# A graph-attention kernel whose sums rotate over four pairs of PSUM banks in place of three fixed ones

### What is the reference?

```python
xt  = einsum('ni,hio->hno', x, W)
src = einsum('hnf,hf->hn', xt, a[:, :64])
dst = einsum('hnf,hf->hn', xt, a[:, 64:])
e   = leaky_relu(src[:, :, None] + dst[:, None, :], 0.2)
att = softmax(where(adj > 0, e, -inf), axis=2)
h   = einsum('hij,hjf->hif', att, xt).transpose(1, 0, 2).reshape(n, 256)
out = layernorm(x + h)
```

### What was edited?

`acc` takes all eight banks, and `tp` becomes a view of the last two. Part i of pass p lies in pair (3p + i) mod 4, so that part 0 of the next pass takes the pair that the old pass did not use, and its parts 1 and 2 the pairs of the old parts 0 and 1. The waits of TensorE at the start of a part are set back by one part accordingly, and pass 1 waits for the last transposes to be read from `tp`.

```diff
-        acc = ctx.enter_context(nc.psum_tensor("acc", [P, 6, 512], fp32))
-        tp = ctx.enter_context(nc.psum_tensor("tp", [P, 2, CW], fp32))
+        acc = ctx.enter_context(nc.psum_tensor("acc", [P, 8, 512], fp32))
...
-        def slot(t, cd):
+        tp = acc[:, 6:8, :]
+
+        def pair(p, part):
+            return (3 * p + part) % 4 * 2
+
+        def slot(p, t, cd):
             q = t * 2 + cd
-            return (q // 3, (q % 3) * 2 * VO) if q < 12 else (q // 2 - 2, (q % 2) * 2 * VO)
+            k, o = (q // 3, (q % 3) * 2 * VO) if q < 12 else (q // 2 - 2, (q % 2) * 2 * VO)
+            return pair(p, k // 2) + k % 2, o
...
-        def acc_part(part, half):
+        def acc_part(p, part, half):
             q0, q1 = PARTS[part]
             n = (q1 - q0) // 2
-            v = acc[:, 2 * part:2 * part + 2, 0:n * 2 * VO].rearrange("p k (s n) -> p k s n", s=n)
+            k = pair(p, part)
+            v = acc[:, k:k + 2, 0:n * 2 * VO].rearrange("p k (s n) -> p k s n", s=n)
             return v[:, :, :, half * VO:(half + 1) * VO]
...
-                    k, o = slot(t, cd)
+                    k, o = slot(p, t, cd)
...
+                if p == 1 and g == 0:
+                    pe.wait_ge(kept, UN)
                 if g in (0, NG - 1):
                     pe.wait_ge(neg_done, p * NG + g + 5)
                     pe.sem_inc(pe_passed, 1)
 
                     for t in range(T):
                         if g == 0 and t in (0, 3, 6):
-                            pe.wait_ge(u_done, 3 * p + PART_OF_ROWS[t] + 1)
+                            pe.wait_ge(u_done, 3 * p + PART_OF_ROWS[t])
                             pe.sem_inc(pe_passed, 1)
```

More of the change, by code:

```diff
@@ L574, in low @@
                     act.wait_ge(added, p + 1)
-                nc.scalar.activation(u_part(part), acc_part(part, 1), ACT.Copy, scale=1.0 / LOW).then_inc(low_done, 1)
+                nc.scalar.activation(u_part(part), acc_part(p, part, 1), ACT.Copy, scale=1.0 / LOW).then_inc(low_done, 1)
             def normalise(c, n, ts):
@@ L768, in high @@
                 dve.wait_ge(low_done, 3 * p + part + 1)
-                nc.vector.tensor_tensor(out=u_part(part), in0=u_part(part), in1=acc_part(part, 0), op=ALU.add).then_inc(u_done, 1)
+                nc.vector.tensor_tensor(out=u_part(part), in0=u_part(part), in1=acc_part(p, part, 0), op=ALU.add).then_inc(u_done, 1)
             def inverse(p):
```

### Where does the old version spend its time?

One profiled execution on the slowest core, in us unless ns is written; L12 is line 12 of the kernel. 1 busy time (PEld: TensorE's weight loads), 2 busy tenths in 40 slices (PEclk: granted clock), 3 DMA queues, 4 the chain that ended last, 5 costly groups with the idle time before them and its releaser, 6 DMA issues.

```text
span 2092.8 us, 74808 instructions
## 1 busy us (share of the span) xinstructions
PE 1979.7 (95%) x33296; PEld 1948.9 (93%) x33296; DVE 1979.0 (95%) x2185; ACT 1957.5 (94%) x1983; POOL 135.1 (6%) x179
## 2 busy tenths in 40 slices
PE   7668999999999999999999999999999999999997
PEld 5567999999999999999999999999999999999997
DVE  3998999999999999999999999999999999999887
ACT  4477999999999999999999999999999999999995
POOL 0210000000020001000010001000010001001000
PEclk9889999999999999999999999999999999999998
DMA  8999999888988988889888988889888898734211
GB/s 294 331 372 379 294 279 275 256 239 246 245 242 242 278 245 234 240 243 281 244 239 238 283 233 241 247 236 280 243 241 242 261 239 230 225 90 124 85 52 42
DMA packets 289935, 498.59 MB, mean 238 GB/s; under 512 B 133008, under 2 KB 142224, under 8 KB 289616
## 3 DMA queue, kind: packets, MB, share of 16 engines
q1 hardware_dynamic: 285408, 477.96, 77.7%
q0 software_dynamic: 4080, 15.73, 2.4%
q10 hardware_dynamic: 128, 0.13, 0.0%
HBM read 438.83 MB, written 25.56 MB: 222 GB/s over the span
## 4 chain that ended last, share of the span: by engine, by line
ACT 48%; PE 31%; DVE 10%; issue 5%; DMA 4%; SPq 1%; DVEq 0%; POOL 0%; POOLq 0%
ACT big L533 46%; PE acc L1014 31%; DMA raw<-in_adj_dram 4%; DVE big L740 3%; DVE big L746 2%; DVE nat L654 1%; ACT big L581 1%; ACT big L575 1%; DVE big L720 1%; DVE nat L660 1%; DVE big L718 1%; DMA v_parts<-big 0%; DMA AT<-in_x_dram 0%; DVE big L769 0%; DVE AT L713 0%
## 5 line engine op out<-in xcount | busy, mean ns | idle before, releaser
L1014 PE MATMUL acc<-big 128*128 128x130 f16 x32768 | 1882.6, 220 | 58.6 <-DVE big L769 32.1
L1014 PEld LDWEIGHTS acc<-big 128*128 128x128 fp8e4 x32768 | 1870.8, 98 | 70.6 <-issue 70.0
L533 ACT ACTIVATE big<-big,d_all 128x1024 int8<-128x1024 f32 x1756 | 1849.2, 1146 | 28.1 <-PE acc L1014 27.8
L740 DVE SCALAR_TENSOR_TENSOR big<-big,AT 128x1024 uint32<-128x1024 uint32 x512 | 623.1, 1217 | 51.6 <-ACT big L533 49.5
L746 DVE SCALAR_TENSOR_TENSOR big<-AT,big 128x1024 uint32<-128x1024 uint32 x512 | 623.5, 1218 | 9.5 <-DVE big L740 0.5
L727 DVE TENSOR_SCALAR big<-big,d_all 128x1024 uint8<-128x1024 f32 x292 | 215.8, 746 | 0.0
L654 DVE TENSOR_SCALAR nat<-raw 128x2048 uint8<-128x2048 int32 x128 | 158.8, 1241 | 5.5 <-DMA raw<-in_adj_dram 5.3
L660 DVE TENSOR_SCALAR nat<-raw 128x2048 uint8<-128x2048 int32 x128 | 159.0, 1242 | 0.0
L667 DVE SCALAR_TENSOR_TENSOR nat<-nat 128x512 uint32<-128x512 uint32 x128 | 87.4, 683 | 0.0
L477 POOL TENSOR_TENSOR wden<-big,ab 128x16 f32<-128x16 f32 x31 | 28.6, 923 | 900.1 <-DVE big L769 900.1
L974 PE MATMUL acc<-big 128*128 128x256 f32 x256 | 61.7, 403 | 1.1 <-DVE AT L713 1.1
(11 more groups left out here) (64 smaller groups left out, 341.9 us busy)
## 6 DMA issues: line engine op xcount, KB each, us to landing
raw<-in_adj_dram SPq DMA_DIRECT2D x256, 1024.0 KB, 8.3
big<-v_parts SPq DMA_DIRECT2D x512, 260.0 KB, 6.4
v_parts<-big SPq DMA_DIRECT2D x16, 1040.0 KB, 7.2
big<-s_rows SPq DMA_DIRECT2D x32, 512.0 KB, 6.8
AT<-in_x_dram SPq DMA_DIRECT2D x16, 512.0 KB, 8.9
big<-in_x_dram POOLq DMA_DIRECT2D x8, 1024.0 KB, 11.5
out_dram<-big POOLq DMA_DIRECT2D x7, 1024.0 KB, 7.9
AT<-nat SPq DMA_TRANSPOSE x112, 8.6
```

What stands on the lines that cost most here:

```text
L533: return nc.scalar.activation(sgn[:, g % NB, :, b, :], sq[:, h % 2], ACT.Sign, bias=dflat[:, r:r + 1], scale=-1.0)
L740: nc.vector.scalar_tensor_tensor(out=word(sgn, g % NB), in0=word(sgn, g % NB), scalar=EDGE[g % 2], in1=edges(c, g), op0=ALU.bitwise_and, o ...
L1014: return nc.tensor.matmul(acc[:, k, o:o + 2 * VO], m[:, g % NB, t // 2, b, t % 2 * P:(t % 2 + 1) * P], Vr[:, v:v + 2 * VO], start=opens, s ...
```

### How fast was the old version?

| | before |
|---|---|
| median of 3 (range) | 2093.32 us (2092.5 to 2096.11) |
| profiled execution, its time / span | 2094.65 / 2092.8 us |
| PE (matmul) busy | 1979.7 us, 95% |
| DVE (VectorE) busy | 1979.0 us, 95% |
| ACT (ScalarE) busy | 1957.5 us, 94% |
| chain that ended last | ACT 48%, PE 31%, DVE 10%, issue 5%, DMA 4% |
| granted TensorE clock, mean | 0.989 of full speed |

### Faster or slower?

Faster: a run takes 0.54% less time than it did.

The changed kernel takes 2082.95 us (median; 2082.52 to 2083.72) against 2092.97 us of the kernel before, measured beside it: a ratio of 0.9946, 95% interval 0.9935 to 0.9957, or 10.0 us less.

What follows compares the result with a forecast made beforehand. The prediction took ScalarE's slack as the ceiling on the gain. Two boundaries in each of seven chunks at 1.13 us give 15.8 us, less some 3: 2093.3 less 13, 2080 us, range 2072 to 2091.

Steps and rivals of the forecast that it cites:

- The wait that goes: At the start of each pass, TensorE's wait for VectorE's add of part 0: nearly all of 29.4 us (26 times) goes.
- What remains comes early enough: At the boundary shown, TensorE could begin 1.03 us earlier; old parts 1 and 2 are read by 1305.55, before 1305.85.
- The ceiling: ScalarE, said to make the masks, waits for TensorE only 20.8 us; after that TensorE would wait for masks.
- The share on the path: About two boundaries in each of seven chunks at 1.13 us, 15.8 us, less some 3 us for passes with less slack.
- reads of PSUM get a tenth of a microsecond longer: Rival: 96 reads each of ScalarE and VectorE slow beside TensorE's writes, nothing gained, about 2105 us; chance of slower 0.05.
- the wait merely moves to the masks: Nearer rival: ScalarE limits every pass, so the boundary wait becomes a mask wait, 2092 us; chance of within 0.2% 0.18.

### Why was the prediction right, and where its sum was off?

The prediction was 2080 us, 13 us less than before, in a range of 2072 to 2091. Measured was 2082.95 us, 10.0 less.

The main cause of the outcome: TensorE no longer waits at the start of a pass until VectorE has read the old sums out of PSUM. With the banks in their new places but the old waits kept, the kernel took 2092.16 us, the time of before (ratio 0.9997, 0.9988 to 1.0007). So it is the early start, and not the place of the banks, that gives the 10 us. The Trainium skill, "Perfetto Trace Analysis", section "Optimization Strategy", says that the same gap, repeating on the engine that should be saturated, can mean that there is too little SBUF or PSUM for the next tile. The trace of before agrees: a wait of 1.13 us in the mean at 26 boundaries, all but one of which a fourth pair of banks took away.

*The wait that goes.* The prediction said that nearly all of 29.4 us of TensorE's waits for VectorE's adds between 300 and 1980 us goes. It did: 0.5 us is left.

*What remains comes early enough.* The prediction said that all that TensorE still waits for at the start of a pass is there in time. This step failed. It looked only at when the old parts are read, not at the masks that the new pass needs first. TensorE's wait for the mask `neg` rose from 4.2 to 19.0 us in that stretch. From 405 us on, where the kernel before waited for no mask, it is 13.3 us: 8.2 at the start of a pass and 5.1 ahead of the last slot of a pass. In all, TensorE's idle time in the sums fell from 58.6 to 45.0 us. With the first `neg` of a pass made earlier, ahead of an adjacency conversion, the kernel took 2082.66 us; between 300 and 1980 us none of the wait for it at the start of a pass was left, and a wait for the add of the old part 0 stood there in its place (9.1 us). The boundary holds several waits one behind the other, and removing the longest uncovers the next.

*The ceiling.* The prediction held that the engine making the masks would take part of the gain, and named ScalarE with 20.8 us of slack. (ScalarE makes most of the signs; the masks are VectorE's.) That the makers take part is shown. With some of their work left out on both engines the change was worth 17.6 us (2075.85 to 2058.26) in place of 10.0. That ScalarE is the ceiling is only half of it. In the changed kernel, less work on ScalarE alone gave 2075.09 us, on VectorE alone 2075.07, on both 2058.26. They limit together: whichever is not relieved stays busy for 99% of the time or more. Of ScalarE's 20.8 us of slack the change used 9.3.

*The share on the path.* The prediction took two boundaries in each chunk of four passes at 1.13 us, some 15.8 us in seven chunks, and took 3 off. This is the term that was mis-sized. A chunk went from 239.08 to 237.93 us, 1.15 us in place of the 2.26, or of the 1.8 that are left when the 3 us are spread over seven chunks. At the longest wait of one chunk it shows why: TensorE stood 1.88 us for the add in the kernel before and stands 1.55 us for masks in the changed one, 0.90 ahead of the last slot and 0.65 at the start of the pass. Seven chunks at 1.15 us are 8.1 of the 10.0 us; where the others came from was not followed, but in the profiled executions the first and the last chunk gained too, 1.0 and 0.7 us. That the forecast of 13 us came so near owes something to that: the seven chunks gave less than it said, and the rest came from places that it did not count.

*The rivals.* The prediction allowed that reads of PSUM get a tenth of a microsecond longer when TensorE writes beside them, for about 2105 us (a tenth on each of one engine's 96 reads is 9.6 us, so some 2103). Such reads cost nothing that shows: the mean of VectorE's adds out of PSUM is 508 ns on the page after and 507 on that before, of ScalarE's copies 461 against 456. That the wait merely moves to the masks was half right: mask waits grew by 15.8 us, where some 31 us of waits for adds went.

After the result I held that the old wait was there only because ScalarE and VectorE run late. That fell in part. With less work on both, in the stretch from 645 to 1823 us, where every pass is lighter, TensorE's wait for the adds went from 21.7 to 4.3 us in the kernel without the change, and the time in which its weight loads stood from 32.6 to 14.7 us, so more than half of the wait was lateness. But the change was then worth more and not less, 17.6 us, and the weight loads stood 3.2 us with it. Whether what stays without the change is VectorE's order of work is open: at one boundary the add stood behind two masks while ScalarE had been waiting for TensorE itself, but VectorE was busy without a stop there.

The last 24.7 us, from the changed kernel to its lighter form, are what the makers hold back. In the lighter form TensorE itself is the limit, at 58.27 us for a pass, 233.1 for a chunk; the changed kernel takes 237.9 for a chunk. How much of the 4.8 us between them lies at the boundaries was not separated.

### What carries over to other kernels?

A gap where an accumulator is handed over can be bought off with a spare pair of banks. But list everything that the first matmuls of the new stage wait for, masks and tables too: the second latest of them bounds the gain. And look for the wait away from the hand-over as well: here 5.1 of the 13.3 us of new waits for `neg` stood ahead of the last slot of a pass. Where three engines are each above 95% busy in the stage, don't count on the whole of the wait removed: here 32.1 us of waits went and the time fell by 10.0. Don't name one of them the ceiling until each has been relieved alone: here either gave 7.9 us and both 24.7.

### What did the runs show of the hardware that was not expected?

TensorE also stands in the middle of a slot, where the profile shows no semaphore that it waits for. Such stops sum to 4.4 us between 300 and 1980 us in the changed kernel, in five waits, and to 3.8 us in three in the kernel before, 3.6 of them in one pass; the longest, 3.1 us, is in the changed kernel with less work on ScalarE and VectorE.

The Trainium skill, "Runtime: NRT & Kernel Launch", section "Instruction fetch mechanics", says that instructions are refilled in blocks of 16 KiB (256 instructions) and that the cost of crossing from one block to the next is mostly hidden. The page after agrees with the block (264 packets and 4.33 MB on the instruction queue, 16.4 KB each). The stops look like the part that isn't hidden: in eight of these nine a 16 KiB packet of the instruction queue had ended 1.38 to 1.52 us before TensorE went on. One of them in the timeline of the changed kernel, within the pass that begins at 703.83, while a residual is loaded and the DMA share is 1.03 (710 to 715 us); its packet ended at 713.17:

```profile
714.56 7.64 PE L1020 MATMUL acc<-big 128*128 128x130 f16 x132 [1.42 <-issue]
```

That the packet was late because of the other traffic is only argued. In the pass of before that begins at 706.29, with the same transfers, there was no such stop; TensorE had just stood 2.11 us at the boundary, but whether that is the reason was not tested.

What a stop costs depends on which engine is the limit. In the changed kernel the chunk with the stop of 1.42 us took 237.90 us and a chunk without any 237.91. With less work on ScalarE and VectorE, where TensorE is the limit, the pass with the stop of 3.1 us took 62.93 us in place of 58.27, 4.66 us more. After that stop the granted clock was 0.50, the lower of its two levels (1.2 of 2.4 GHz), from 708.8 to 711.0 us; after the stop of 1.42 us it stayed at 1.00.
